# Two adjacency compares moved from GpSimd to the vector engine, and the weight transfers moved to the scalar engine's queue

## The diff under test

The loop in which GpSimd compares the first two quarters of block 0 is gone. `turn_unit` now does that compare on the vector engine ahead of each quarter's first transpose, for block 0 as for the others: ahead of unit 0 (end of chunk 5) and of unit 2 (in the split stage). The five weight transfers are issued on the scalar engine's queue at the start of its program, a_att's first; the sync engine issues all of x without a break. The last hunk is a branch that these inputs do not take.

```diff
-            load_x(0)
-
-            sp.wait_ge(consts_set, 4)
-            sp.dma_start(wg[1:P, 0, 0:D - 1], w_gcn[0:P - 1, :]).then_inc(weights_loaded, 16)
-            sp.dma_start(wg[:, 1, 0:D - 1], w_gcn[P - 1:D - 1, :]).then_inc(weights_loaded, 16)
-            sp.dma_start(wa[:, 0, 0:D], w_att[1:P + 1, :]).then_inc(weights_loaded, 16)
-            sp.dma_start(wa[0:P - 1, 1, 0:D], w_att[P + 1:D, :]).then_inc(weights_loaded, 16)
-            sp.dma_start(a2b[:, :], a_att[D:2 * D, :].rearrange("d o -> o d").to_broadcast([P, D])).then_inc(weights_loaded, 16)
-            for c in range(1, CHUNKS):
+            for c in range(CHUNKS):
                 load_x(c)
...
-            for q in range(NRAW):
-
-                pool.wait_ge(adj_loaded[q], 16 * QUAD)
-                pool.tensor_scalar(raw[q], raw[q], 0.0, None, ALU.is_gt).then_inc(is_set, 1)
...
+            act.dma_start(a2b[:, :], a_att[D:2 * D, :].rearrange("d o -> o d").to_broadcast([P, D])).then_inc(weights_loaded, 16)
+            act.wait_ge(consts_set, 4)
+            act.dma_start(wa[:, 0, 0:D], w_att[1:P + 1, :]).then_inc(weights_loaded, 16)
+            act.dma_start(wa[0:P - 1, 1, 0:D], w_att[P + 1:D, :]).then_inc(weights_loaded, 16)
+            act.dma_start(wg[1:P, 0, 0:D - 1], w_gcn[0:P - 1, :]).then_inc(weights_loaded, 16)
+            act.dma_start(wg[:, 1, 0:D - 1], w_gcn[P - 1:D - 1, :]).then_inc(weights_loaded, 16)
             deviation(0)
...
                 if u % 2 == 0:
-                    if not (isinstance(ib, int) and ib == 0 and q < NRAW):
-                        dve.wait_ge(adj_loaded[q], (ib + 1) * (16 * QUAD))
-                        dve.tensor_scalar(raw[q], raw[q], 0.0, None, ALU.is_gt).then_inc(is_set, 1)
+                    dve.wait_ge(adj_loaded[q], (ib + 1) * (16 * QUAD))
+                    dve.tensor_scalar(raw[q], raw[q], 0.0, None, ALU.is_gt).then_inc(is_set, 1)
                     dve.wait_ge(is_set, ib * QTR + (q + 1))
```

More of the change, by code:

```diff
@@ L1093, in _ @@
             with dve.Else():
-                dve.wait_ge(is_set, NRAW)
+                for q in range(NRAW):
+                    dve.wait_ge(adj_loaded[q], 16 * QUAD)
                 dve.wait_ge(transposed, 2)
```

## What the kernel has to compute

```python
h = jnp.maximum(_layernorm(x, axis=-1), 0.0)
logx = logmap0(h, c)                      # arccosh(h0) * y / |y|, row by row
Wx = logx[:, 1:] @ W_gcn
tmp = jnp.concatenate([jnp.zeros((N, 1)), Wx], axis=1)
h_in = logmap0(proj(expmap0(tmp, c), c), c)
h = h_in @ W_att
e = h @ a_att[:F_] + (h @ a_att[F_:]).T
att = softmax(jnp.where(adj > 0, e, MASK_FILL), axis=1)
h_prime = att @ h
emb = proj(elu(h_prime), c)
out = x + expmap0(sigmoid(logmap0(emb, c)), c)
```

## Baseline

| what | value |
|---|---|
| time, median of 3 runs | 1129.65 us (1129.61 to 1131.49) |
| span of the profiled execution | 1130.5 us |
| TensorE (PE) busy | 1030.0 us, 91% |
| vector engine (DVE) busy | 856.8 us, 76% |
| scalar engine (ACT) busy | 858.3 us, 76% |
| GpSimd (POOL) busy | 236.7 us, 21% |
| PE busy in 27 to 62 us | 34.80 of 35 us, granted clock 1.00 |
| PE busy in 62 to 106 us | 9.65 of 44 us, granted clock 0.65 |
| PE busy in 106 to 150 us | 37.55 of 44 us, granted clock 0.89 |
| PE busy in 250 to 312 us | 61.69 of 62 us, granted clock 1.00 |

### Profiler output for the unedited kernel

One profiled execution on the slowest core, in us unless ns is written; L12 is line 12 of the kernel. 1 busy time (PEld: TensorE's weight loads), 2 busy tenths in 40 slices (PEclk: granted clock), 3 DMA queues, 4 the chain that ended last, 5 costly groups with the idle time before them and its releaser, 6 DMA issues.

```text
span 1130.5 us, 16702 instructions
## 1 busy us (share of the span) xinstructions
PE 1030.0 (91%) x4912; PEld 525.6 (46%) x5003; DVE 856.8 (76%) x1922; ACT 858.3 (76%) x1610; POOL 236.7 (21%) x265
## 2 busy tenths in 40 slices
PE   1933969999999999999999999999999999999991
PEld 1733834444444444444444444445454444444541
DVE  3999889866586858586867676777868686868576
ACT  2942968767878787878787878787878878787873
POOL 0177004222121211212121212030302121210000
PEclk9975989999999999999999999999999999999996
DMA  7950009999799998979696969798999999999011
GB/s 162 219 89 1 1 14 203 219 206 179 123 163 164 156 179 137 197 118 216 103 217 102 216 105 212 121 197 137 181 150 168 150 167 151 166 154 163 1 38 40
DMA packets 157403, 160.58 MB, mean 142 GB/s; under 512 B 5170, under 2 KB 153264, under 8 KB 157360
## 3 DMA queue, kind: packets, MB, share of 16 engines
q0 software_dynamic: 135168, 134.23, 72.8%
q1 hardware_dynamic: 22192, 25.82, 8.9%
HBM read 285.86 MB, written 8.39 MB: 260 GB/s over the span
## 4 chain that ended last, share of the span: by engine, by line
PE 83%; DVE 10%; ACT 2%; issue 2%; SPq 1%; DMA 1%; DVEq 0%; ACTq 0%
PE acc L533 75%; PE hp L557 5%; PE acc L503 2%; DVE junk_v L691 2%; DVE c L644 2%; DVE gbuf L838 2%; DMA xz<-in_x 1%; ACT gbuf L342 1%; DVE gbuf L831 1%; DVE st L639 1%; ACT junk_a L349 1%; DVE mT L724 1%; SPq L256 0%; SPq L253 0%; DVE xz L685 0%
## 5 line engine op out<-in xcount | busy, mean ns | idle before, releaser
L533 PE MATMUL acc<-ms,gbuf 128*128 128x512 bf16 x4005 | 885.9, 380 | 11.4 <-ACT ms L397 4.6
L397 ACT ACTIVATE ms<-mT,s 128x512 bf16<-128x512 bf16 x1024 | 639.3, 708 | 110.0 <-PE acc L533 94.3
L533 PEld LDWEIGHTS acc<-ms,gbuf 128*128 128x128 f16 x4096 | 400.6, 98 | 487.2 <-issue 5.3
L303 POOL DMA_DIRECT2D xz<-in_adj x128 | 86.0, 678 | 514.6 <-DVE mT L724 443.2
L724 DVE STREAM_TRANSPOSE mT<-raw 128x2048 uint32<-128x2048 uint32 x64 | 146.4, 2303 | 55.8 <-ACT ms L397 52.2
L303 POOL DMA_DIRECT2D raw<-in_adj x128 | 108.1, 853 | 261.7 <-DVE mT L724 219.8
L724 DVE STREAM_TRANSPOSE mT<-xz 128x2048 uint32<-128x2048 uint32 x64 | 147.9, 2311 | 13.0 <-ACT ms L397 6.3
L503 PE MATMUL acc<-wg,gbuf 128*128 128x256 f32 x256 | 68.9, 417 | 36.0 <-ACT gbuf L355 17.8
L410 ACT ACTIVATE xz<-xz 128x256 f32<-128x256 f32 x64 | 24.5, 408 | 74.1 <-DVE xz L880 72.3
L719 DVE TENSOR_SCALAR xz<-xz 128x8192 bf16<-128x8192 bf16 x32 | 72.8, 2275 | 0.0
L503 PEld LDWEIGHTS acc<-wg,gbuf 128*128 128x128 f32 x256 | 50.1, 206 | 47.4 <-ACT gbuf L355 23.0
(11 more groups left out here) (131 smaller groups left out, 624.4 us busy)
## 6 DMA issues: line engine op xcount, KB each, us to landing
raw<-in_adj POOLq DMA_DIRECT2D x128, 512.0 KB, 11.1
xz<-in_adj POOLq DMA_DIRECT2D x128, 512.0 KB, 8.9
xz<-in_x SPq DMA_DIRECT2D x32, 256.0 KB, 11.9
xz<-in_x SPq DMA_DIRECT2D x16, 512.0 KB, 8.4
out_rows<-xz SPq DMA_DIRECT2D x16, 512.0 KB, 9.4
wa<-in_L_gnn_W_att SPq DMA_DIRECT2D x1, 128.0 KB
gbuf<-in_L_gnn_a_att SPq DMA_DIRECT2D x1, 128.0 KB
wg<-in_L_gnn_W_gcn SPq DMA_DIRECT2D x1, 127.5 KB
```

Source lines behind the costliest of these rows:

```text
L303: pool.dma_start(dst, adj_v[ib, a, :, :, q * QN:(q + 1) * QN]).then_inc(adj_loaded[q], 16)
L397: act.activation(ms[:, (u % 2) * UT + j, :], src, ACT.Copy, scale=beta[:, u * UT + j:u * UT + j + 1]).then_inc(scaled, 1)
L533: i = pe.matmul(acc[b][h][:, :], g[:, t, part, h * P:(h + 1) * P], ms[:, t % SLOTS, :], start=(t == 0 and part == 0), stop=(t == TILES - 1 ...
```

## Forecast, written ahead of the run

TensorE was taken to bound most of the span, so an earlier main stage ends earlier one for one. The sum was 1129.65 - 37.9 + 4.6 - 7 = 1089.4 us; predicted 1089, 1084 to 1096 in 8 of 10 cases.

## On the chip

Change in run time: +0.37%.

The changed kernel took 1135.43 us (1133.44 to 1136.07) where the kernel before took 1130.65 us in the same session; the ratio is 1.0037, with a 95% interval of 1.0024 to 1.0050. It is slower by about 4.8 us, a change of 0.4%, and the forecast was 1089.

What follows compares the result with a forecast made beforehand.

Steps and rivals of the forecast that it cites:

- GpSimd's compares: Node stage: GpSimd's two compares hold up two vector instructions on the chain; without them 37.9 us of standstill go.
- two compares of 2.28 us: Vector compares put in instead, one in chunk 5, one in the split stage, charged in full: plus 4.6 us.
- The strongest way to the other side: Node stage: something else, such as adjacency transfers, held the two instructions: 1134 us; no chance of its own, slower overall 0.02.
- The term that failed: Start: weights and x's second chunk, issued some 10 us earlier on two queues, save about 7 us, perhaps 2 to 9.
- One of its premises: Start: x's second chunk lands at 26.7 us because its issue began only at 12.94.
- The slow TensorE clock: Node stage: the slow clock behind the standstill should go too; most of its loss was caught up later, so nothing added.

## Review

### Why the prediction was wrong

- **The cause.** The weights landed at 59.1 us and not at 21.9, and the node stage can't multiply without them. Of the five weight transfers two have 127 rows. Alone on their way they kept the 16 transfer engines busy to a share of 0.07 at 24 GB/s, about one sixteenth, so one engine. In the changed kernel all 8.4 MB of x were issued beside them, and from 40 us the adjacency too, so that one engine had the weights' rows to carry besides its sixteenth of x. With each of the two transfers cut into 112 and 15 rows, and nothing else but the count that the fold waits for altered, the changed kernel took 1090.94 us and not 1135.43: 44.5 us hung on the shape of two transfers. An estimate of the size: while x streams, the trace has 227 GB/s at a full busy share, some 14 for each engine; 0.26 MB of weights and 0.52 MB of x on one engine then take about 56 us, near the 59.1 measured. It leaves out the adjacency, and no view shows an engine by itself. Nor is it shown how much of the delay came through the issue of the last transfer, one of 128 rows, which the scalar engine's queue had through only at 40.9.
- **What the skill says of it.** The Trainium skill, page DMA: Bandwidth & Descriptors, section on why a DMA increments its semaphore by 16, states that a transfer of 127 partitions goes to one engine and one of 128 or 96 to 16; the share of 0.07 for the transfers of 127 rows and the 1090.94 us with them cut agree. Its section Queues, rings and completion order says that each engine takes turns between the queues packet by packet; no run here shows the turns themselves, but weights that finish only at 59.1 us beside x and the adjacency fit it.
- **GpSimd's compares.** It was said that they hold two vector instructions for 37.9 us on the chain, that this goes, and that two compares of 2.28 us come back, 4.6 in sum. This was right: with the compares alone moved the kernel took 1098.94 us, 31.9 us under the kernel before, and the two instructions fell to their 0.41 and 0.16 us. The forecast for this half was 33.3; 1.1 us of the difference is a first multiply at 28.27 and not 27.12. How the two terms share the sum was not measured. The strongest way to the other side was that the adjacency's transfers and not the compares held the two instructions, which gave 1134 us. The same run refutes it, for the transfers stayed in it; that the changed kernel's 1135.43 lies beside that figure is a coincidence.
- **The term that failed.** It was said that weights and x, issued some 10 us earlier on two queues, share the transfer engines and that the multiplies start about 7 us earlier, perhaps 2 to 9. They started 37.2 us later. The step took 16 engines as one pool, in which 0.65 MB beside 8.4 MB costs little. The step did not ask how many engines each transfer uses; the busy share of 0.07 in the kernel before, from 9 to 13 us, answered that. One of its premises fell too: x's second chunk was said to land at 26.7 us because its issue began only at 12.94. With x held back until the weights were there it was issued from 20.0 on and landed at 26.65 all the same. So the start of its issue did not set its landing; that it stood behind the weights on their one engine in the kernel before fits this, and was not traced. Before, x's first chunk went ahead and the rest of x came behind the weights, so the one engine had little else to do. The unbroken issue of x took that order away.
- **The sizes agree.** The multiplies start 37.2 us later in the changed kernel. The compares gave 31.9, or 33.0 without the 1.1 us by which that run's first multiply came later, so 4.2 to 5.3 us of loss were due; 4.8 were measured. With the cut weights the first multiply starts at 20.55, 6.6 us earlier than in the kernel before, and the time of 1090.94 lies 2 us from the forecast of 1089: the sum held once the weights were spread. The slow TensorE clock (granted 0.65 from 62 to 106 us in the kernel before, 1.00 with the compares alone moved) was put at nothing, and the sum does not need it.
- **A queue starved by x, or slow by itself?** Neither. The cut transfers went through the scalar engine's queue beside the same x and were there by 15.37; the uncut ones, on that queue with x held back, landed at 20.0, and that kernel took 1096.99 us.

### What to carry to other kernels

Before a transfer is moved to run beside a long stream, ask how many transfer engines it uses: look in the trace for a stretch in which it is alone, and read the busy share (0.07 is about one of 16). A transfer with an awkward number of rows, 127 here, is cut into pieces that spread, 112 and 15 here, or it stays ahead of the stream. And when one change has a sound half and an untested half, time the halves apart: here they were worth -31.9 us for the compares and, with these moved, 1135.43 - 1098.94 = +36.5 us for the weights.

### What the runs showed of the hardware that was not expected

- Issuing a transfer can hold the issuing engine itself: the scalar engine spent 11.12 and 26.44 us on two issues in the changed kernel, 5.50 and 5.54 with x held back, and at most 1.00 with the weights cut. An engine with work of its own, as the scalar engine has, loses that time; here it was hidden behind the wait for the weights, which landed 18 us after the last issue was through. In every run that has transfers of 127 rows, the held weight issues are those right behind one, in the kernel before too (3.77 and 5.16 us, on the sync engine); what held it is not shown.
- x gained too from the cut: the sync engine's 32 issues took 27.36 us in sum and not 38.79, and the wait for x's fifth chunk ended at 30.89 us and not at 40.35. An engine that was late with its part of each x chunk, for the weights' rows it had to carry, would give this; no view shows an engine by itself.
- Not every vector instruction stops under a GpSimd compare. With the weights alone moved, eight statistics instructions with one input took their usual 2.71 us although GpSimd's compares began 0.59 us into them, and the next one, an add with two inputs, stopped for 17.04 us. The Trainium skill, page SBUF — State Buffer, section Who interferes with whom, says that a vector instruction with two inputs in that memory blocks against a GpSimd instruction that reads it, and one with at most one input outside the two-port modes does not; the trace agrees, 2.71 us beside 17.04.
